# Attention with an output layer on one core: order of the work around the boundary between query chunks, and where the V tiles are projected

### What does this kernel compute?

```python
# x: (4, 512, 64, 64); CI = 128; n = 64*64 = 4096
q = einsum('oc,bcn->bon', wq, xf) + bq[:, None]
k = einsum('oc,bcn->bon', wk, xf) + bk[:, None]
v = einsum('oc,bcn->bon', wv, xf) + bv[:, None]
energy = einsum('bci,bcj->bij', q, k)
attn = softmax(energy, axis=-1)
out = einsum('bcj,bij->bci', v, attn)
out = einsum('oc,bcn->bon', wo, out) + bo[:, None]
x = out.reshape(b, c, h, w) + x
# second layer: four groups of 128 channels, each with its own 128x128 matrix
out = einsum('bhwij,ijk->bhwik', xr, wc)
x = gelu(x + out, approximate=False)
```

### What was edited?

V's four key tiles of a chunk are projected two in slot 1 (between the scores and the values), one in slot 2 (ahead of the scores) and one in slot 4 (after the values). The high parts of x parts 0 and 1 are made by ScalarE at the boundary, between the Gelu of the output parts, and their low parts by GpSimd ahead of its first subtraction; parts 2 and 3 stay in the slots. `odd_nat` has three buffers, and its sums lag five slots. The broadcast of the sum comes after the last output part. ScalarE makes the first whole exponential between the two halves of the first high part. Output parts 0 and 1 leave from `odd_nat[:, 2, :]` and `max_sb[:, 1, :]` and not from `x_raw`. For image 0, x for the second layer comes from a copy in DRAM into `xs_hi`.

```diff
-        V_AT = 2
+        V_AHEAD_VALUES = (0, 1)
+        V_AHEAD_SCORES = (2,)
+        V_LATE = {4: (3,)}
+        XS_HI_AT = 2
+        XS_EDGE = 2
-        NAT_LAG = 3
+        NAT_LAG = 5
-        y_buf = [x_raw[:, 0, :], x_raw[:, 1, :], stage_hi[:, :].bitcast(fp32), stage_lo[:, :].bitcast(fp32)]
-        odd_nat = sb("odd_nat", [P, 2, QC])
+        odd_nat = sb("odd_nat", [P, NATS, QC])
+        y_buf = [odd_nat[:, 2, :], max_sb[:, 1, :], stage_hi[:, :].bitcast(fp32), stage_lo[:, :].bitcast(fp32)]
...
# SyncE
+                if m < CHUNKS:
+                    sp.wait_ge(x0_copied, 16 * (m + 1))
+                    sp.dma_start(xs_hi[:, c, :].bitcast(fp32), x0_dram[m, :, c, :]).then_inc(xy_loaded[c], 16)
+                    return
...
+                if g < CHUNKS:
+                    sp.dma_start(x0_dram[g], x_v[:, 0, :, g * QC:(g + 1) * QC]).then_inc(x0_copied, 16)
...
                     if project and p == XS_OUT_AT:
                         spill_xs(n)
+                        if g < G - CHUNKS - 1:
+                            load_xk(g + 1, range(XS_EDGE))
...
# TensorE
-                    if project and p == V_AT:
-                        for c in range(CT):
-                            pe.wait_ge(xk_loaded[c], 16 * (g + 1))
-                        pe.wait_ge(q_lo_done, n)
-                        if y:
-                            pe.wait_ge(y_saved, START + CT * (g - 1))
-                        project_v(0, x_raw, w_ps)
+                    if project and p == 2:
+                        for k in V_AHEAD_SCORES:
+                            project_v(k, x_raw, w_ps)
...
                     if p:
+                        if project and p == 1:
+                            for c in range(CT):
+                                pe.wait_ge(xk_loaded[c], 16 * (g + 1))
+                            pe.wait_ge(q_lo_done, n)
+                            if y:
+                                pe.wait_ge(y_saved, START + CT * (g - 1))
+                            for k in V_AHEAD_VALUES:
+                                project_v(k, x_raw, w_ps)
...
                         values(p - 1, g)
-                    if project and V_AT < p < V_AT + PT:
-                        project_v(p - V_AT, x_raw, w_ps)
+                    if project and p in V_LATE:
+                        for k in V_LATE[p]:
+                            project_v(k, x_raw, w_ps)
...
                 if ahead:
                     max_broadcast(g + 1)
-                sum_broadcast(g)
                 if y:
                     pe.wait_ge(xy_loaded[3], 16 * g if raw else xy_count(g - 1))
                     pe.wait_ge(y_saved, START + CT * (g - 1) + 1)
                     layer2(3, raw, y_ps[3])
+                sum_broadcast(g)
...
# ScalarE
                     act.activation(even_hi[:, 0, :], s_sb[:, 0, 0, :], ACT.Exp)
+                    exp_tile(0, 0, 0, g, first)
...
+            def split_edge(c, g):
+                act.wait_ge(xk_loaded[c], 16 * (g + 2))
+                act.wait_ge(xs_spilled, 32 * (g + 1))
+                split_x(c, x_raw)
...
                 if y:
+                    act.wait_ge(natsum_done, CHUNKS * (g + 1) - 2)
                     for c in range(CT - 1):
+                        if c == 1:
+                            act.wait_ge(max_folded, g + 2)
                         layer2(c, g - 1, y_buf[c], y_ps[c], not project)
+                        if edge and c < XS_EDGE:
+                            split_edge(c, g)
...
# GpSimd
+                if project and not first:
+                    for c in range(XS_EDGE):
+                        split_x(c, n, x_raw)
                 pool.wait_ge(maxb_saved, g + 1)
...
# VectorE
                 if p == 0:
+                    if y_of is not None:
+                        dve.wait_ge(y_stored[1], 16 * y_of)
                     dve.tensor_copy(max_sb[:, :, :], s_ps[:, 0, :, :]).then_inc(max_done, 1)
...
-                total(g)
                 if ahead:
                     max_columns(g + 1)
+                total(g)
                 split_sum(g)
```

More of the change, by code:

```diff
@@ L31, in attention_conv_kernel @@
     SPLIT = 3
+    NATS = 3
     TILES = SPLIT * CHUNKS
@@ L48, in attention_conv_kernel @@
               for part in ("nat", "hi", "lo")]
+    x0_dram = nc.dram_tensor("x0_scratch", [CHUNKS, P, CT, QC], fp32, kind="Internal").ap()
     vn_dram = nc.dram_tensor("v_nat_scratch", [G, P, P], fp32, kind="Internal").ap()
@@ L110, in attention_conv_kernel @@
         max_all = sb("max_all", [P, QC])
+        y_buf = [odd_nat[:, 2, :], max_sb[:, 1, :], stage_hi[:, :].bitcast(fp32), stage_lo[:, :].bitcast(fp32)]
+        y_buf_tail = [x_raw[:, 0, :], x_raw[:, 1, :], y_buf[2], y_buf[3]]
         sum_sb = sb("sum_sb", [P, QC])
@@ L158, in attention_conv_kernel @@
         xs_spilled = sem("xs_spilled")
+        x0_copied = sem("x0_copied")
         m_split_hi = sem("m_split_hi")
@@ L213, in attention_conv_kernel @@
         Q_OUT_AT = 13
-        Y_LOAD_AT = 10
         XS_OUT_AT = 9
@@ L310, in load_xs, with load_xk @@
                     sp.wait_ge(y_ready, CT * (m - 1) + c + 1)
+                if m < CHUNKS:
+                    sp.wait_ge(x0_copied, 16 * (m + 1))
+                    sp.dma_start(xs_hi[:, c, :].bitcast(fp32), x0_dram[m, :, c, :]).then_inc(xy_loaded[c], 16)
+                    return
                 sp.dma_start(xs_hi[:, c, :].bitcast(fp32), xs_dram[0][m, :, c, :]).then_inc(xy_loaded[c], 16)
                 sp.dma_start(xs_lo[:, c, :].bitcast(fp32), xs_dram[1][m, :, c, :]).then_inc(xy_loaded[c], 16)
-            def load_xk_part(g, c):
+            def load_xk(g, parts):
                 n = g + CHUNKS
[L317 to L321, removed]
-                    sp.wait_ge(vx_ready, n)
[L323 to L328, removed]
-                for c in range(CT):
-                    if g == 1:
-                        sp.wait_ge(vx_ready, n)
-                        sp.wait_ge(xs_lo_done, CT * (n - 1) + c + 1)
-                    sp.dma_start(x_raw[:, c, :], x_part(n, c)).then_inc(xk_loaded[c], 16)
[L335 to L341, removed]
+                if g:
+                    sp.wait_ge(vx_ready, n)
+                    sp.wait_ge(xs_lo_done, CT * (n - 1) + max(parts) + 1)
+                for c in parts:
+                    sp.dma_start(x_raw[:, c, :], x_part(n, c)).then_inc(xk_loaded[c], 16)
             def store(m, c, of):
@@ L352, in period @@
                 n = g + CHUNKS
-                if g < 2:
-                    load_xk(g)
+                if g < CHUNKS:
+                    sp.dma_start(x0_dram[g], x_v[:, 0, :, g * QC:(g + 1) * QC]).then_inc(x0_copied, 16)
                 if t == 0 and g:
@@ L359, in period @@
                 for p in range(PAIRS):
-                    if 0 < g <= CHUNKS and p == Y_LOAD_AT:
-                        load_xy(g - 1)
-                    if g > CHUNKS and project and p in XS_IN_AT:
+                    if g and project and p in XS_IN_AT:
                         for c in XS_IN_AT[p]:
@@ L385, in period @@
                     sp.dma_start(x_last_lo.bitcast(fp32), xs_dram[1][g]).then_inc(x_last_loaded, 16)
[L386 to L389, removed]
+                y_of = y_buf if g < G - 1 else y_buf_tail
+                if g < G - CHUNKS - 1:
+                    load_xk(g + 1, range(XS_EDGE, CT))
                 if g:
-                    store(g - 1, 0, y_buf[0])
+                    store(g - 1, 0, y_of[0])
                 if g + 2 < G:
@@ L394, in period @@
                 if g:
[L395 to L407, removed]
+                    for c in range(1, CT):
+                        store(g - 1, c, y_of[c])
             def load_weights(i, w):
@@ L436, in _ @@
                     load_first(CHUNKS - 1)
+                    load_xk(0, range(CT))
                 spill_q(n)
@@ L529, in values @@
                     pe.wait_ge(expn_done, CHUNKS * g + p // 2 + 1)
-                    mm = pe.matmul(pv_ps[:, :], v_nat[:, p // 2, :], odd_nat[:, p // 2 % 2, :], start=False,
+                    mm = pe.matmul(pv_ps[:, :], v_nat[:, p // 2, :], odd_nat[:, p // 2 % NATS, :], start=False,
                                    stop=(p == LAST))
@@ L535, in layer2 @@
                 if raw:
-                    pe.matmul(to, M_nat[:, c, :], x_raw[:, c, :], start=True, stop=False)
+                    pe.matmul(to, M_nat[:, c, :], xs_hi[:, c, :].bitcast(fp32), start=True, stop=False)
                 else:
@@ L766, in exp_hi, with exp_tile @@
                     act.activation(odd_hi[:, :], s_sb[:, p, 0, :], ACT.Exp)
+            def exp_tile(p, i, h, g, first):
+                if not first or i >= 2:
+                    act.wait_ge(sums_done, TILES * g + i - 1)
+                elif i == 0:
+                    act.wait_ge(v_lo_done, CHUNKS)
+                    act.wait_ge(q_lo_done, CHUNKS)
+                act.activation(p_ps[:, i % 2, :], s_sb[:, p, h, :], ACT.Exp).then_inc(exps_done, 1)
```

(56 more changed lines are left out.)

### Where does the old version spend its time?

How to read it: one execution, slowest core, us unless ns; L and a number is a source line. 1 busy time by engine, 2 the same in 40 slices (tenths; PEclk the granted TensorE clock), 3 DMA queues, 4 the chain that set the end, 5 groups by cost and what they waited for, 6 DMA issues and landing times.

```text
span 2105.6 us, 31713 instructions
## 1 busy us (share of the span) xinstructions
PE 2048.8 (97%) x8908; PEld 1553.3 (74%) x8908; DVE 1827.8 (87%) x2397; ACT 1774.0 (84%) x2622; POOL 1711.1 (81%) x959
## 2 busy tenths in 40 slices
PE   8999999999999999999999999999999999999997
PEld 7877777777777777777777777777777776777764
DVE  3378889888888888888988898888898999999997
ACT  4477889888889888889888888888888888888886
POOL 3378888988889888889887789888889888888884
PEclk9999999999999999999999999999999999999999
DMA  5212332324553334443456432344454422222212
GB/s 185 81 56 93 130 138 88 120 77 150 197 192 107 111 117 150 158 145 106 145 184 204 159 126 99 102 158 149 163 171 160 152 70 70 70 70 70 70 42 98
DMA packets 130661, 259.51 MB, mean 123 GB/s; under 512 B 15024, under 2 KB 34480, under 8 KB 124208
## 3 DMA queue, kind: packets, MB, share of 16 engines
q1 hardware_dynamic: 130608, 258.80, 37.1%
HBM read 134.22 MB, written 124.52 MB: 123 GB/s over the span
## 4 chain that ended last, share of the span: by engine, by line
PE 71%; DVE 12%; issue 9%; ACT 5%; DMA 2%; POOL 1%; SPq 1%; ACTq 0%; DVEq 0%; POOLq 0%
PE s_ps L479 8%; PE s_ps L480 8%; PE s_ps L481 8%; PE pv_ps L530 7%; PE pv_ps L479 6%; PE pv_ps L480 6%; PE pv_ps L481 6%; DVE sum_sb L1049 4%; PE w_ps L510 4%; PE w_ps L479 3%; PE w_ps L481 3%; PE w_ps L480 3%; DVE max_sb L1026 3%; DVE even_lo L1041 3%; PE s_ps L552 1%
## 5 line engine op out<-in xcount | busy, mean ns | idle before, releaser
L928 POOL TENSOR_TENSOR s_sb<-s_sb,max_all 128x1024 f32<-128x1024 f32 x474 | 1136.0, 2418 | 0.0
L1026 DVE TENSOR_TENSOR max_sb<-s_ps,max_sb 128x1024 f32<-128x1024 f32 x480 | 583.1, 1215 | 36.7 <-ACT s_sb L744 30.2
L744 ACT ACTIVATE s_sb<-s_ps 128x1024 f32<-128x1024 f32 x512 | 526.2, 1028 | 91.0 <-PE s_ps L481 38.3
L1049 DVE TENSOR_TENSOR sum_sb<-p_ps,sum_sb 128x512 f32<-128x512 f32 x736 | 499.2, 678 | 0.0
L479 PE MATMUL s_ps<-q_hi,k_lo 128*128 128x512 f32 x1024 | 487.0, 476 | 10.2 <-DVE max_sb L1023 5.3
L775 ACT ACTIVATE p_ps<-s_sb 128x512 f32<-128x512 f32 x768 | 435.7, 592 | 1.7 <-DVE sum_sb L1049 1.7
L481 PE MATMUL s_ps<-q_hi,k_hi 128*128 128x512 f32 x1024 | 402.7, 393 | 0.0
L480 PE MATMUL s_ps<-q_lo,k_hi 128*128 128x512 f32 x1024 | 402.5, 393 | 0.0
L1041 DVE TENSOR_TENSOR even_lo<-p_ps,even_hi 128x512 fp32r<-128x512 f32 x512 | 348.7, 681 | 59.5 <-ACT p_ps L775 59.4
L914 POOL TENSOR_TENSOR rsum_all<-odd_nat,rsum_all 128x512 f32<-128x512 f32 x224 | 294.9, 1316 | 106.8 <-ACT odd_nat L779 106.8
L479 PEld LDWEIGHTS s_ps<-q_hi,k_lo 128*128 128x128 f32 x1024 | 192.6, 188 | 109.4 <-issue 36.2
(11 more groups left out here) (175 smaller groups left out, 3191.7 us busy)
## 6 DMA issues: line engine op xcount, KB each, us to landing
x_raw<-in_x_dram SPq DMA_DIRECT2D x128, 256.0 KB, 5.4
xs_hi_scratch<-xs_hi SPq DMA_DIRECT2D x24, 1024.0 KB, 4.4
xs_lo_scratch<-xs_lo SPq DMA_DIRECT2D x24, 1024.0 KB, 7.2
xs_hi<-xs_hi_scratch SPq DMA_DIRECT2D x92, 256.0 KB, 4.9
xs_lo<-xs_lo_scratch SPq DMA_DIRECT2D x92, 256.0 KB, 5.8
out_dram<-x_raw SPq DMA_DIRECT2D x62, 256.0 KB, 3.5
q_hi_scratch<-stage_hi SPq DMA_DIRECT2D x31, 256.0 KB, 2.2
q_lo_scratch<-stage_lo SPq DMA_DIRECT2D x31, 256.0 KB, 2.6
```

What stands on the lines that cost most here:

```text
L744: act.activation(s_sb[:, p, :, :], s_ps[:, p % 2, :, :], ACT.Copy).then_inc(s_saved, 1)
L928: pool.tensor_tensor(s_sb[:, p, :, :], s_sb[:, p, :, :], max_all[:, None, :].broadcast_to([P, 2, QC]), ALU.subtract)\
L1026: dve.tensor_tensor(max_sb[:, :, :], s_ps[:, p % 2, :, :], max_sb[:, :, :], ALU.max)\
L1049: dve.tensor_tensor(sum_sb[:, :], p_ps[:, i % 2, :], sum_sb[:, :], ALU.add)\
```

### What were the times without the change?

| | |
|---|---|
| time, median of 3 runs | 2107.22 us (2106.04 to 2109.79) |
| the profiled execution: its time, its span | 2107.38 us, 2105.6 us |
| PE (TensorE matmul) busy | 2048.8 us, 97% |
| PEld (weight load) busy | 1553.3 us, 74% |
| DVE (VectorE) busy | 1827.8 us, 87% |
| ACT (ScalarE) busy | 1774.0 us, 84% |
| POOL (GpSimd) busy | 1711.1 us, 81% |
| DMA | 259.51 MB, mean 123 GB/s |
| TensorE's granted clock, mean | 0.997 |

### What did the forecast say?

TensorE was taken to bound the kernel, with gains only at chunk boundaries: minus 0.5 to 0.6 us in 23 projecting chunks, about 12 to 13 us, the eight last within 2 us; forecast 2095 us, range 2084 to 2109.

### What happened to the run time?

Change in run time: +0.53%.

The changed kernel takes 2118.29 us (median of 5 runs, 2117.61 to 2120.84) where the kernel before takes 2107.22 us. The ratio is 1.0053, with a 95% interval of 1.0041 to 1.0064: about 11 us slower.

A forecast was written before the change was run, and what follows sets the result against it.

The forecast's parts named there:

- the gain of 0.5 to 0.6 us in each projecting chunk: Projecting chunks: minus 0.2 (gap), 0.6 (values), 0.1 to 0.2 (V groups), plus 0.4 (scores); times 23 about 12 to 13 us.
- The splits at the boundary: Chunk boundary: two splits might hold back the maximum's copy and GpSimd's first subtraction by over 2 us; only a slower-case risk.
- The later broadcast and reciprocal: Chunk boundary: a gap of about 0.2 us vanishes, but broadcast and 3.36 us reciprocal start about 1.2 us later.
- the wait of the second scores: Chunk boundary: the second pair of scores reuses the bank and now waits 0.3 to 0.5 us for the reciprocal.
- The V tiles: Slot 1: two tiles, about 1.7 us, run while VectorE makes the first remainders, for which the second value tile waits today.
- filling the wait of the values: Slot 1: projection work covers the values' wait for remainders, minus 0.6 us per projecting chunk.
- fewer groups: Projecting chunks: fewer separate V groups, minus 0.1 to 0.2 us each.
- inside a chunk TensorE alone sets the pace: Inside a query chunk: TensorE's products follow each other without a gap; TensorE is busy 97% of the span.
- Loads and copy "off the path": Earlier x loads and the copy of image 0: claimed to be off the path, with no cost in the sum.
- The other side: Slower case: boundary splits delay other work or a store out of the maximum's buffer lands late; 0.4 us each, 2117 us; chance 0.14.

### Why was the prediction wrong?

The forecast was 2095 us, faster by 12; measured were 2118.3 us, slower by 11. **The main cause of the loss is that GpSimd's two splits of x stand at the chunk boundary, where they share time with VectorE's three SBUF operations on the column sum.** With this half of the splits alone moved back into the slots the kernel took 2107.97 us, 10.3 us less, and was level with the kernel before (ratio 1.0004, 0.9995 to 1.0014). A second step failed beside it: the gain of 0.5 to 0.6 us in each projecting chunk did not come. A regular period takes 63.47 us in the changed kernel, 63.36 us with GpSimd's splits in the slots, and 63.44 us in the kernel before, so even without the main loss the kernel stays 13 us above the forecast.

- **The splits at the boundary.** The prediction took them into account only as a delay by over 2 us of the copy of the maximum and of GpSimd's first subtraction, and left them out of the sum. Mostly neither was late: from chunk 2 on the copy starts 3.7 to 4.0 us after the fold of the maximum (VectorE's last step on it ahead of the transposes) in both kernels, and is 0.4 to 1.0 us later than before at boundaries 8, 15, 16 and 23 only; the first subtraction starts 0.68 us after the copy as before, and 0.3 to 0.9 us later in five places. What the step missed is that GpSimd's operations and VectorE's lengthen each other when both work on SBUF: total, cast and low part of the sum took 1.21, 1.30 and 1.64 us against 0.69, 0.42 and 0.69. The Trainium skill (SBUF — State Buffer, section Who interferes with whom) says that VectorE and GpSimd share one pair of ports under an exclusive lock, that a VectorE cast or copy can run in a mode that takes it, that an operation with two SBUF inputs contends with a GpSimd instruction that reads SBUF, and that an operation with at most one SBUF input outside those modes does not. The trace agrees: total and low part have two SBUF inputs and were lengthened beside GpSimd, the cast (whose mode the trace doesn't name) was too, while the maximum over columns, from PSUM, kept its 0.69 us. The lock itself is not seen, only the longer instructions.
- **Why only some chunks.** The price is not paid evenly. With the splits early, the cast (1.28 us) is caught and at times part of the total, and the low part is still in time. Where the store of q lands late, ScalarE's Gelu, its splits and then GpSimd's start 0.5 to 1.5 us later and cover the low part too; four periods were 1.0 to 2.3 us longer for it. With ScalarE's wait for that store moved behind two Gelu the kernel took 2111.0 us, 7.3 us less, with every low part at 694 ns or less and these four periods at 63.5 us. An average over all chunks hides this; the list of period lengths shows it at once.
- **The later broadcast and reciprocal.** The prediction priced the wait of the second scores at 0.3 to 0.5 us, and 0.6 us were shown in 28 chunks, 16.5 us in all. The direction was right; the reciprocal starts 1.4 to 1.5 us later than before, where 1.2 had been reckoned. What these waits cost net no run shows: the seven periods without projection have them too and are 0.15 us shorter than before. But the order also protects against the late low part: with the broadcast put back ahead of the last output part, and the splits still at the boundary, the kernel took 2140.2 us, with 37.1 us of waits for the low part. In the last chunk the late broadcast costs 1 to 2 us, which the sum left out.
- **The V tiles.** The prediction gave 0.7 to 0.8 us a period to them (0.6 for filling the wait of the values, 0.1 to 0.2 for fewer groups). The waits for remainders did fall, from 21.9 to 10.2 us, yet with V put back to slots 2 to 5 they were 14.9 us and a regular period grew by only 0.2 us (the whole by 6.9 us). This term was mis-sized, and with it, as far as one chunk shows, the step that inside a chunk TensorE alone sets the pace. In that chunk (the one that follows boundary 12) the changed kernel is 0.14 us ahead of the kernel before as the projection of K begins in slot 7, and it is 0.04 us behind when the scores of slot 8 begin. There they wait for the running maximum, which ends at 917.09 us in the lines below: VectorE had stood for 1.08 us for ScalarE's copy of V, where it stood 0.86 us before, and ScalarE had made the high part for slot 6 late, since that needs the values of slot 4. This is read from one period of each trace and wasn't taken apart by a run:

```profile
910.79 1.06 ACT L751 ACTIVATE even_hi<-s_sb 128x1024 fp32r<-128x1024 f32 x1
...
912.65 0.27 ACT L726 ACTIVATE stage_nat<-w_ps 128x128 f32<-128x128 f32 x1
```
```profile
913.01 0.56 DVE L1028 TENSOR_TENSOR stage_lo<-w_ps,stage_hi 128x384 fp32r<-128x384 f32 x1 [1.08 <-ACT stage_nat L726]
...
915.88 1.21 DVE L1039 TENSOR_TENSOR max_sb<-s_ps,max_sb 128x1024 f32<-128x1024 f32 x1
```
```profile
916.70 0.40 PE L462 MATMUL w_ps<-xs_hi,wT_hi 128*128 128x512 f32 x1
917.15 0.50 PE L460 MATMUL s_ps<-q_hi,k_lo 128*128 128x512 f32 x1
```

  The lines are of the changed kernel: ScalarE, VectorE and TensorE ahead of slot 8. The scores start 0.45 us after the product before them, where 0.23 us is the pace.
- **ScalarE's half of the splits.** The sum had no term for it, and it is the largest gain that the runs show: with GpSimd's half in the slots, ScalarE's half at the boundary made the kernel 17.8 us faster (2108.0 us against 2125.8 with both in the slots), 0.76 us a period. With both in the slots a period takes 64.1 us for 63.4 before, so the other parts of the change together cost about 0.7 us a period, though the place of V among them helps. Which part does it was not taken apart.
- **Loads and copy "off the path".** They are not quite. With V in slot 1 the first x must be there sooner. In the changed kernel its loads stand ahead of a store of q, and ScalarE waited 8.94 us for that store where it waited 5.98; with the loads put back behind it TensorE waited 3.6 us for x, and the time stayed at 2120.1 us. The copy of image 0 was not tested by itself.
- **The other side.** The prediction named a time of 2117 us for it, close to the measured one by chance: it was to come from each boundary losing 0.4 us, by a late subtraction or a late store of the output, and the regular periods lost nothing.

What isn't settled: the changed kernel with GpSimd's splits in the slots has periods 12, 15, 20 and 23 of regular length and a regular period of 63.36 us for 63.44, and still isn't faster than the kernel before. From the first copy of the maximum to the last its trace is 4.1 us shorter than that of the kernel before, 1.8 us of it in the period up to chunk 1; the first copy comes 1.9 us later and the last chunk takes 1.7 us more, which takes nearly all of it back. A kernel without these two losses wasn't run. Period 8 (64.97 us) shows a wait of 0.92 us for a reload of k in the changed kernel, and it stays in the kernel with GpSimd's splits back in the slots (65.00 us), so it isn't part of the main cause.

### What carries over to other kernels?

Idle time of an engine can be something that another engine lives on: before work is put into a hole of GpSimd, look at which VectorE operations run in it, and whether they work on SBUF alone. Where a split has two halves on two engines, price and move each half by itself; here ScalarE's half at the boundary helped (a period fell from 64.1 to 63.4 us, with GpSimd's half in the slots in both kernels) and GpSimd's cost 10 us. And write out the lengths of all periods rather than one: much of the loss lay in four periods of 31, and a boundary that one happens to look at is most likely a regular one.

### What did the runs show of the hardware?

- A cast of 128x512 from SBUF to SBUF on VectorE took 0.42 us alone and 1.28 us beside GpSimd's operations on SBUF; a tensor_tensor with two SBUF inputs took 0.69 us alone and 1.64 us, up to 1.73 us for the fold of the maximum in chunk 1. The 736 additions to the sum with one operand in PSUM took 0.68 us each (675 to 685 ns) in a kernel in which GpSimd was busy 82% of the time.
- GpSimd pays too: its two half subtractions took 3.12 us for 2.52.
- A transfer that nothing on TensorE waits for, the store of q, made single periods 1.0 to 2.3 us longer: it held up ScalarE's Gelu by 0.5 to 2.0 us, with it the splits of ScalarE and GpSimd, and beside these the low part took 1.64 to 1.67 us. With the wait for it moved, these periods took 63.5 us.
